# More chunks of the last batch transposed by VectorE, in unbroken runs, with twelve read buffers

## The edit

The last batch has 35 chunks in blocks where it had 29. Chunks 4 to 14 and 45 to 49 are in blocks without a gap, and between them three of five are. The read buffers of the last batch, which lie in slabs that are free by then, are twelve and not six. The turns of the last batch are no longer spread evenly over it: each group is turned four steps before its own step.

```diff
-RAWS, LAST_RAWS = 3, 6
+RAWS, LAST_RAWS = 3, 12
...
-LAST_TURNED = (0, 2, 4)
-LAST_GROUPS = len(LAST_TURNED) * GROUP_CHUNK
+LAST_TURNED = (2, *range(4, 15), 16, 17, 19, 21, 22, 24, 26, 27, 29, 31, 32, 34, 36, 37, 39, 41, 42, 44, *range(45, 50))
+LAST_BLOCK_LEAD = 4
...
         def in_blocks(w):
 
             b, a = divmod(w, CHUNKS)
-            return w >= BLOCKS_FROM and (a % 5 in LAST_TURNED and a > 0 if b == B - 1 else a in TURNED)
+            return w >= BLOCKS_FROM and (a in LAST_TURNED if b == B - 1 else a in TURNED)
...
         def turn_step(w, i):
 
-            if w < (B - 1) * CHUNKS:
-                return w * GROUP_CHUNK + 2 * i - 7
-            e = (block_number[w] - first_last) * GROUP_CHUNK + i
-            return (B - 1) * STEPS + 1 + e * 5 * GROUP_CHUNK // LAST_GROUPS
+            return w * GROUP_CHUNK + (i - LAST_BLOCK_LEAD if w >= (B - 1) * CHUNKS else 2 * i - 7)
```

## The program it belongs to

```python
def _L0_conv_ref(X, pattern, Wq, bq, Wk, bk):
    pat_k = pattern @ Wk.T + bk
    qry = jnp.einsum('bnld,ed->bnle', X, Wq) + bq
    weight = jnp.einsum('kd,bnld->bnlk', pat_k, qry) / temperature
    weight = jax.nn.softmax(weight, axis=3)
    return jnp.einsum('bnlk,kd->bnld', weight, pattern)
...
x = x + _L0_conv_ref(_gn(x), pattern, Wq, bq, Wk, bk)   # _gn: group norm, G=32
```

## Baseline

| | |
|---|---|
| time, median of 3 runs | 2384.44 us (2382.15 to 2386.78) |
| the profiled execution | 2383.38 us, span 2381.1 us |
| PE (TensorE matmul) busy | 2301.0 us (97%) |
| DVE (VectorE) busy | 2158.5 us (91%) |
| ACT (ScalarE) busy | 2174.8 us (91%) |
| POOL (GpSimd) busy | 1227.1 us (52%) |
| chain of waits, share of PE | 95% |
| granted TensorE clock | 0.999 |
| DMA | 736.87 MB, mean 309 GB/s; under 512 B 583584 of 727841 packets |

### Its profile

The page is one execution under the profiler, slowest core; times in us unless marked ns, Lnnn a source line. Parts: engine busy times, 40 slices in busy tenths (PEclk is TensorE's granted clock), DMA queues, the critical chain, the costliest instruction groups (busy, mean ns, idle before and its releaser), DMA issues.

```text
span 2381.1 us, 71836 instructions
## 1 busy us (share of the span) xinstructions
PE 2301.0 (97%) x20608; PEld 2290.6 (96%) x20608; DVE 2158.5 (91%) x11324; ACT 2174.8 (91%) x6835; POOL 1227.1 (52%) x1240
## 2 busy tenths in 40 slices
PE   0699999999999999999999999999999999999999
PEld 0599999999999999999999999999999999999999
DVE  6899998999989998999989999899998999988887
ACT  0499999999999999999999999999999999999998
POOL 0155555555555555555555555555555555555555
PEclk9999999999999999999999999999999999999999
DMA  9899999999999999999999999999999999798997
GB/s 385 313 308 326 324 343 299 289 321 352 336 289 304 336 327 333 283 332 302 352 332 269 324 331 332 313 286 346 324 328 302 304 327 340 235 243 214 275 286 214
DMA packets 727841, 736.87 MB, mean 309 GB/s; under 512 B 583584, under 2 KB 584096, under 8 KB 727456
## 3 DMA queue, kind: packets, MB, share of 16 engines
q1 hardware_dynamic: 668992, 496.12, 70.9%
q10 hardware_dynamic: 58464, 236.15, 25.6%
HBM read 496.24 MB, written 235.93 MB: 307 GB/s over the span
## 4 chain that ended last, share of the span: by engine, by line
PE 95%; DVE 2%; DMA 2%; SPq 0%; issue 0%; POOL 0%; ACT 0%; DVEq 0%; ACTq 0%
PE mix_ps L689 34%; PE logit_ps L673 34%; PE turn_ps L682 16%; PE xT_ps L653 11%; DVE stats L464 2%; DMA slab<-in_x_dram 2%; SPq L253 0%; PE logit_ps L632 0%; DVE shift_sb L515 0%; PE logit_ps L639 0%; PE logit_ps L626 0%; ACT y_sb L397 0%; POOL spread L351 0%; POOL dev L349 0%; DVE shift_sb L524 0%
## 5 line engine op out<-in xcount | busy, mean ns | idle before, releaser
L375 POOL TENSOR_TENSOR x_sb<-x_sb,y_sb 128x384 f32<-128x384 f32 x959 | 962.3, 1004 | 836.2 <-ACT y_sb L397 835.9
L397 ACT ACTIVATE y_sb<-mix_ps,rsum 128x128 f32<-128x128 f32 x3597 | 1057.0, 369 | 69.1 <-DVE rsum L531 42.8
L515 DVE CUSTOM_DVE_ANT_0 shift_sb<-logit_ps,bias_sb 128x128 f32<-128x128 f32 x3600 | 895.7, 299 | 172.9 <-PE logit_ps L673 164.2
L689 PE MATMUL mix_ps<-pat_aug,prob_sb 128*128 128x129 f32 x7200 | 1002.2, 275 | 0.9 <-ACT prob_sb L410 0.8
L689 PEld LDWEIGHTS mix_ps<-pat_aug,prob_sb 128*128 128x128 f32 x7200 | 898.2, 192 | 2.1 <-ACT y_sb L397 1.2
L673 PE MATMUL logit_ps<-M_sb,xT_sb 128*128 128x128 f32 x4842 | 672.9, 275 | 0.0
L464 DVE BATCH_NORM_STATS2 stats<-slab 128x6 f32<-128x360 f32 x1280 | 652.4, 520 | 5.2 <-DMA slab<-in_x_dram 5.2
L410 ACT ACTIVATE prob_sb<-turn_ps 128x384 f32<-128x384 f32 x1200 | 607.9, 507 | 1.6 <-PE turn_ps L682 1.4
L673 PEld LDWEIGHTS logit_ps<-M_sb,xT_sb 128*128 128x128 f32 x4842 | 604.4, 192 | 0.0
L682 PE MATMUL turn_ps<-ident,shift_sb 128*128 128x128 f32 x3600 | 589.1, 273 | 0.0
L404 ACT ACTIVATE shift_sb<-shift_sb,low_sb 128x128 f32<-128x128 f32 x1200 | 484.9, 404 | 12.6 <-DVE low_sb L515 12.6
(11 more groups left out here) (58 smaller groups left out, 582.7 us busy)
## 6 DMA issues: line engine op xcount, KB each, us to landing
slab<-in_x_dram SPq DMA_DIRECT2D x400, 576.0 KB, 8.2
x_sb<-in_x_dram SPq DMA_DIRECT2D x320, 576.0 KB, 6.6
out_dram<-x_sb ACTq DMA_DIRECT2D x319, 576.0 KB, 6.0
raw_sb<-in_x_dram SPq DMA_DIRECT2D x368, 144.0 KB, 6.8
out_dram<-slab ACTq DMA_DIRECT2D x80, 576.0 KB, 4.8
slab<-in_x_dram SPq DMA_DIRECT2D x116, 144.0 KB, 5.8
out_dram<-x_sb ACTq DMA_DIRECT2D x1, 384.0 KB, 2.3
out_dram<-x_sb ACTq DMA_DIRECT2D x1, 192.0 KB, 2.5
```

What stands on the lines that cost most here:

```text
L375: pool.tensor_tensor(group_columns(g), group_columns(g), y_sb[:, g % DOUBLE, :], ALU.add).then_inc(added, 1)
L397: last = act.activation(tile(y_sb, g % DOUBLE, t), tile(mix_ps, g % BANKS, t, C, W1), ACT.Copy, scale=rsum[:, g % RING, t:t + 1])
L515: last = dve.tensor_tensor_reduce(tile(shift_sb, g % RING, t), tile(logit_ps, g % BANKS, t), bias_sb[:, :], 1.0, HIGHEST, ALU.add, ALU.min ...
L689: last = pe.matmul(tile(mix_ps, g % BANKS, t, W1, W1), tile(prob_sb, g % DOUBLE, t), pat_aug[:, :], start=True, stop=True)
```

## Measured

Run time stayed within half a per cent, up by 0.2%.

The changed kernel takes 2390.07 us (median of 14 runs, 2383.65 to 2395.78), the kernel before 2384.41 us (14 runs, 2382.15 to 2387.37). The ratio is 1.002, with a 95% interval of 1.0011 to 1.003: a little slower. The profiled execution took 2392.72 us. It is one of the longer ones, so what it shows is larger than the median's share; five of the 14 runs (2383.65 to 2385.87 us) lie within the range of the kernel before.

A forecast was written before the change was run, and what follows sets the result against it. The prediction took TensorE to bound the kernel in the last batch. From 2384.4 us it took off 6.0 us of transposes and added 0.8 us, giving 2379.2 us, range 2377 to 2386.

The forecast's parts named there:

- the gain on TensorE: Last batch: 18 groups lose three transposes each, 54 instructions at 0.110 us, taking 6.0 us off the path that sets the end.
- VectorE with a turn in every step: In the gapless runs a VectorE step takes 1.67 us against TensorE's 1.66; under 0.5 us, perhaps 0.5 us more at run edges.
- cost nothing or about 1 us: Expected cost of the last batch's added block reads, with about 12 us of backlog hidden.
- a lead of 18 us, less 5.8 us for landing: Some 11 steps, 18 us, from a read's issue to its turn; landing takes 5.8 us, so about 12 us of backlog are hidden.
- The wanted 354 GB/s: Where every chunk is in blocks, 3 x 0.59 MB fall on 5.0 us; only whole-chunk traffic had come near, 385 at the start.
- strongest way to the other side: Block reads of chunks 4 to 14 and 45 to 49 late, 6 us or more past the gain, 2391 us; slower had 0.14.

## Review

### Why the prediction was wrong

**The main cause.** The kernel became 5.7 us slower because the block reads of the last batch, 128-byte pieces, come later than they are needed, above all in the gapless run of chunks 45 to 49. In the profiled run VectorE waits 11.7 us for them, which outweighs the 6.0 us gained. With the same five chunks read as whole rows, the same bytes in as many DMAs, the kernel took 2378.43 us and not 2390.07. With the run at the end as the only addition of chunks (31 in blocks) it took 2391.84 us; with the run of chunks 4 to 14 as the only one (33 chunks), 2384.26 us. The twelve buffers and the new places of the turns cost nothing: where they were the only difference, up to chunk 44, the last batch went as fast as before to 0.01 us.

**Right: the gain on TensorE.** The forecast took 6.0 us, 54 transposes, off the path. Where the reads come in time, that is what comes out: with eight ninths of the last stores left out the kernel took 2377.82 us, 6.7 us under the kernel before beside it, and the last batch was 6.1 us shorter in the trace. In the changed kernel itself 4.2 us had been gained by chunk 13 and were held up to chunk 38.

**Right: VectorE with a turn in every step.** The forecast had VectorE keep TensorE's pace in the gapless runs. In the run of chunks 4 to 14 groups followed each other by 1.66 and 1.67 us; VectorE was busy for 48.02 of 50 us and TensorE for all 50.00.

**Wrong: the reads "cost nothing or about 1 us".** This is the step that failed; in the profiled run the reads cost 11.7 us of waits. The forecast saw the load, and then let a lead of 18 us, less 5.8 us for landing, hide it: 12 us. Three things were wrong in that.
- The 12 us were too many. 18 us from the issue to the turn is right for the first of a chunk's four DMAs (17.4 to 18.5 us at chunks 45, 47 and 49 of the kernel before), but the four are issued one behind the other and hold SyncE for 5.1 to 7.1 us there. From the last issue to the first turn 9.8 to 12.3 us were left at chunks 29 to 49, and from the last landing 6.8 to 8.4 us. In that stretch SyncE stood behind its own earlier reads and never rested: three chunks of five in blocks already used all that the reads could get. That could have been read from the trace beforehand.
- The use of it was never summed. A chunk in blocks with its second read took 7.8 us in the line, the computation 5.0 us; over five chunks that is 14 us, more than was there. And the run of chunks 4 to 14 had spent most of it already: from last issue to first turn it was 18.7 us at chunk 4 and 5.1 us at chunk 13. With four middle chunks taken out of the blocks (31 left) it was 15.9 us at chunk 42 and still fell to 3.0 us at chunk 48, and the kernel took 2385.76 us.
- The wanted 354 GB/s were set against 385 GB/s of whole-chunk traffic. While the reads of chunks 6 to 14 were issued (2105 to 2165 us of the changed kernel), the DMA engines showed a share of 1.03 at 240 GB/s.

The forecast's own strongest way to the other side, block reads that arrive late in both runs, with 2391 us, is what happened at the end; it got too small a chance, and the range ended at 2386 us. In chunks 4 to 14 no turn waited in the profiled run, and one wait stood before chunk 42, outside both.

**The small pieces fill the DMA engines, and the stores add to it.** With eight ninths of each store from chunk 11 of the last batch on left out, a chunk took 6.8 us and not 7.8, and no turn waited; 6.8 us are still more than the 5.0 us of the computation. With whole rows instead of 128-byte pieces SyncE was held for 2.2 to 2.8 us a chunk and not 6.1 to 6.6. The Trainium skill, in "DMA: Bandwidth & Descriptors" under "Specifications", names 512 bytes as the smallest transfer at line rate; the trace agrees in direction, by those two numbers. The Trainium skill, in "DMA: Bandwidth & Descriptors" under "Issuing engines are not separate DMA queues", says that DMAs from all engines run on the same 16 and interleave. The run with most of the stores left out agrees, since ScalarE issues the stores and SyncE the reads.

**More lead alone does not mend it.** With the block reads issued twelve chunks ahead, no turn waited, but TensorE waited 7.11 us in the profiled run for an ordinary read behind them in the same line. The kernel took 2385.12 us, the same as before the change; three of its ten runs took 2376.34 to 2380.49 us, so the gain is there in some executions.

**Gaps on TensorE may cost more than their length.** In the changed kernel the granted clock was 0.83 from 2340 to 2362 us and 0.85 in the 10 us after, with the gaps that the late reads left on TensorE; in the 5 us after the longest, 3.24 us, it was 0.50, and from 2360 to 2365 us, after one of 1.35 us, 0.66. The last batch there lost 2.9 us more than the waits explain. With the block reads issued twelve chunks ahead it was 0.77 over the 15 us about the one gap of 7.11 us, and 2.0 us were lost beyond the wait. In the other runs the clock stayed at 1.00 up to 2370 us, though TensorE stood still for up to 2.26 us at a time, and gains and waits add up to within 0.7 us. So the length of one gap alone does not tell whether the clock falls. That the lower clock is the 2.9 and 2.0 us was not tried by itself. The Trainium skill, in "TensorE: Matmul & The Clock Gate" under "What's actually happening", has two levels, 1.2 and 2.4 GHz; three transposes in a row took 0.90 us after the gap of 7.11 us and 0.49 us before it, and six matmuls of the logits 1.65 us after the gap of 3.24 us and 0.83 us before it, in agreement.

**What stays open.** The execution times of the changed kernel lie in two groups (2383.65 to 2385.87 and 2389.52 to 2395.78 us), and only one of the upper group was profiled; what makes an execution fall in one or the other is not known. How much of the loss belongs to the run of chunks 4 to 14 where both are present was not told apart: it leaves 2.8 to 5.1 us between last issue and first turn at chunk 13, but with the end's reads made cheap the kernel reaches 2378.43 us with that run in place.

### What to carry to other kernels

When an engine is relieved by more reads, compare the pace of the issue line (time between the issue groups of an in-order queue that never rests) with the pace of use, and sum the difference over the dense stretch; set it against the time from last issue to use, measured in the trace, and not against the lead that the program text seems to give. Here, with the share of the DMA engines already near 1, a saving that was paid in small packets was paid back in waits, and a longer lead moved the wait to what else stood in that line.

### What the runs showed of the hardware that was not expected

- A DMA of 144 KB in 128-byte pieces holds the issuing engine: four of them 6.1 to 6.6 us at the end of the changed kernel, against 2.2 to 2.8 us for four with the same bytes in whole rows. With whole rows SyncE was free sooner and the backlog showed in the landing instead, up to 16.7 us. So neither the landing time nor the issue time alone shows how late a read is.
- The share of the DMA engines did not tell late reads from timely ones: in the changed kernel it was 1.06 at 281 GB/s from 2240 to 2290 us, without a wait, and 0.99 at 260 GB/s in the next 50 us, with waits.
- About one gap of 7.11 us on TensorE (2330 to 2345 us) the granted clock was 0.77, and about gaps of up to 2.26 us in other runs it stayed at 1.00; but in the changed kernel, after gaps of 3.24 and 1.35 us within 15 us, it was 0.50 and 0.66 over 5 us each.
